# Steady passes of an attention stage as a loop of four on three engines

## The edit

On VectorE, ScalarE and TensorE, passes 6 to 29 become a hardware loop of six iterations of four passes; passes 0 to 5 and 30 to 36 stay written out, and so does all of GpSimd's program. Inside the loop the group number depends on a register, so wait values and addresses of tiles of x do as well. Choosing and ranking move into the loop with register addresses. The best values go to a small tile `bests` first and are copied to `N.best` chunk by chunk. The wait for the constant `earlier` moves to the first logits. `settle` is an increment of a semaphore that nobody waits for.

```diff
+    EARLY, QUAD, QUADS = 6, 4, 6
+    QUADS_END = EARLY + QUAD * QUADS
...
-    def passes(body, first=0, last=LAST):
-
-        for i in range(first, last + 1):
-            body(i // 2, i % 2, i // 2)
+    def passes(eng, body):
+
+        for i in range(EARLY):
+            body(i // 2, i % 2, i, None)
+        with eng.Fori(0, QUADS) as q:
+            for at in range(EARLY, EARLY + QUAD):
+                body(QUAD // 2 * q + at // 2, at % 2, at, q)
+        for i in range(QUADS_END, LAST + 1):
+            body(i // 2, i % 2, i, None)
...
+                if q is not None and at == EARLY:
+                    links["before"] = K.links
+                    K.links = K.PER_QUAD * q + links["before"]
+                if at == QUADS_END:
+                    K.links = links["before"] + K.PER_QUAD * QUADS
+                if LATE < at <= NG + LATE:
                     dve.wait_ge(l_ready, i - LATE)
-                    K.best_of(dve, 2 * (i - LATE - 1), place(i - LATE - 1))
+                    settle(dve, passed)
+                    K.best_of(dve, place(at - LATE - 1), passed)
...
-                if isinstance(i, int) and i in RANKS:
-                    c = RANKS[i]
-                    K.positions(dve, rank_ps, c, FIRST[c], CHUNKS[c])
+                if at in RANKS:
+                    c, n = RANKS[at], CHUNKS[RANKS[at]]
+                    K.positions(dve, rank_ps, c if q is None else q, FIRST[c] if q is None else 2 * QUAD * q, n)
...
-                if i - 1 in CHOOSES:
-                    c = CHOOSES[i - 1]
-                    K.choose(dve, FIRST[c], CHUNKS[c])
-            passes(body)
+                if at - 1 in CHOOSES:
+                    c, n = CHOOSES[at - 1], CHUNKS[CHOOSES[at - 1]]
+                    K.choose(dve, FIRST[c] if q is None else 2 * QUAD * q, n)
+            passes(dve, body)
...
-                    if RANKS[i] == 0:
-                        pe.wait_ge(earlier_made, 1)
-                        pe.wait_ge(R.later_loaded, 16 * R.later)
-                    K.rank_matmuls(pe, rank_ps, RANKS[i], CHUNKS[RANKS[i]])
+                    K.rank_matmuls(pe, rank_ps, c, CHUNKS[RANKS[at]])
...
-            passes(body)
+            passes(pe, body)
...
-        self.step(dve, *[dve.max(self.N.best[:, first + u, :], self.logits[:, t, :]) for u, t in tiles])
+        self.step(dve, *[dve.max(self.bests[:, t, :], self.logits[:, t, :]) for t in tiles])
+        if passed is not None:
+            settle(dve, passed)
...
-        step, N, tiles = self.step, self.N, slice(first, first + n)
-        step(dve, dve.tensor_copy(self.index_f[:, 0:n, :], self.index[:, 0:n, 0:N.top]))
+        step, N, tiles = self.step, self.N, bass.ds(first, n)
+        step(dve, dve.tensor_copy(self.index_f[:, 0:n, :], self.index[:, 0:n, 0:N.top]),
+             dve.tensor_copy(N.best[:, tiles, :], self.bests[:, 0:n, :]))
```

More of the change, by code:

```diff
@@ L324, in _, with body @@
             bias(1)
-            def body(p, k, low):
+            def body(p, k, at):
                 i = 2 * p + k
@@ L329, in body @@
                     bias(i + 2)
-                if k == 1 and low >= 1 and within(i - LATE, NG):
+                if k == 1 and at >= LATE and within(i - LATE, NG):
                     inverse(p - 1)
-                if 2 * low + k >= LATE and within(i - LATE, NG):
+                if at >= LATE and within(i - LATE, NG):
                     second(i - LATE)
@@ L337, in _ @@
                 if i <= LAST:
-                    body(i // 2, i % 2, i // 2)
+                    body(i // 2, i % 2, i)
                 ranked = [FIRST[c + 1] for at, c in RANKS.items() if at < i]
@@ L410, in shares, with keep_logits @@
                                   ALU.mult).then_inc(ao_ready, 1)
-            def keep_logits(r):
+            def keep_logits(r, low):
                 dve.wait_ge(l_done, r + 1)
-                dve.tensor_tensor(K.logits[:, place(r), :], l_ps.rearrange("p (u e) -> p u e", u=2),
+                dve.tensor_tensor(K.logits[:, place(low), :], l_ps.rearrange("p (u e) -> p u e", u=2),
                                   br[:, :].rearrange("p (a e) -> p a e", a=1).broadcast_to([P, 2, E]), ALU.add).then_inc(l_ready, 1)
@@ L434, in _, with body @@
             DEV.second_half(dve)
-            def body(p, k, low):
+            links = {}
+            def body(p, k, at, q):
                 i = 2 * p + k
                 scored, added = within(i, NG), within(i - 1, NG)
-                routed = 2 * low + k >= LATE and within(i - LATE, NG)
-                if LATE < i <= NG + LATE:
+                routed = at >= LATE and within(i - LATE, NG)
+                if q is not None and at == EARLY:
[4 more added lines that the diff above has]
+                if LATE < at <= NG + LATE:
                     dve.wait_ge(l_ready, i - LATE)
-                    K.best_of(dve, 2 * (i - LATE - 1), place(i - LATE - 1))
+                    settle(dve, passed)
+                    K.best_of(dve, place(at - LATE - 1), passed)
                 if within(i + 2, NG):
@@ L466, in body @@
                 if routed:
-                    keep_logits(i - LATE)
-                if i - 1 in CHOOSES:
-                    c = CHOOSES[i - 1]
-                    K.choose(dve, FIRST[c], CHUNKS[c])
-            passes(body)
+                    keep_logits(i - LATE, at - LATE)
+                if at - 1 in CHOOSES:
+                    c, n = CHOOSES[at - 1], CHUNKS[CHOOSES[at - 1]]
+                    K.choose(dve, FIRST[c] if q is None else 2 * QUAD * q, n)
+            passes(dve, body)
             K.starts(dve)
@@ L542, in body @@
                     evacuate(i, 0)
-            passes(body)
+            passes(act, body)
         @block.tensor
@@ L616, in _, with body @@
             proj_xk(1, 1, 0)
-            def body(p, k, low):
+            def body(p, k, at, q):
                 i = 2 * p + k
                 r = i - LATE
-                routed = 2 * low + k >= LATE and within(r, NG)
-                ranks = isinstance(i, int) and i in RANKS
+                routed = at >= LATE and within(r, NG)
+                ranks = at in RANKS
+                c = RANKS.get(at) if q is None else q
                 if within(i, NG):
@@ L643, in body @@
                     if ranks:
-                        pe.wait_ge(K.read, RANKS[i] + 1)
+                        pe.wait_ge(K.read, c + 1)
                     for u in range(2):
@@ L651, in body @@
                     pe.wait_ge(rT_ready, r + 1)
-                    if r == 0:
+                    if at == LATE:
                         pe.wait_ge(R.later_loaded, 16 * R.later)
+                        pe.wait_ge(earlier_made, 1)
                     if needed(r):
@@ L1100, in __init__ @@
         self.nc, self.A, self.R, self.N, self.links = nc, A, R, N, 0
+        self.PER_QUAD = 4 * 4 + 4 + 8
         self.xn_all = sb("xn_all", [P, TILES, N.row])
         self.logits = sb("logits", [P, most, E])
-        self.index = sb("index", [P, most, 8], U32)
+        self.index, self.bests = sb("index", [P, most, 8], U32), sb("bests", [P, most, 8])
         self.index_f = sb("index_f", [P, most, K])
@@ L1188, in begin, with best_of @@
         step(dve, dve.tensor_copy(self.base[:, :], self.start[:, :]))
-    def best_of(self, dve, first, places):
-        tiles = list(enumerate(range(places.start, places.stop)))
-        self.step(dve, *[dve.max(self.N.best[:, first + u, :], self.logits[:, t, :]) for u, t in tiles])
-        self.step(dve, *[dve.max_index(self.index[:, t, :], self.N.best[:, first + u, :], self.logits[:, t, :]) for u, t in tiles])
+    def best_of(self, dve, places, passed=None):
+        tiles = range(places.start, places.stop)
+        self.step(dve, *[dve.max(self.bests[:, t, :], self.logits[:, t, :]) for t in tiles])
+        if passed is not None:
+            settle(dve, passed)
+        self.step(dve, *[dve.max_index(self.index[:, t, :], self.bests[:, t, :], self.logits[:, t, :]) for t in tiles])
     def choose(self, dve, first, n):
-        step, N, tiles = self.step, self.N, slice(first, first + n)
-        step(dve, dve.tensor_copy(self.index_f[:, 0:n, :], self.index[:, 0:n, 0:N.top]))
+        step, N, tiles = self.step, self.N, bass.ds(first, n)
+        step(dve, dve.tensor_copy(self.index_f[:, 0:n, :], self.index[:, 0:n, 0:N.top]),
+             dve.tensor_copy(N.best[:, tiles, :], self.bests[:, 0:n, :]))
         step(dve, *[dve.tensor_tensor(N.hit[:, k, tiles, :], self.over_tiles(self.e_f[:, :], n),
@@ L1391, in _ @@
                     dve.wait_ge(l_ready, G + 1)
-                    K.best_of(dve, CHUNK * CHOSEN_AT[G], slice(0, CHUNK))
+                    K.best_of(dve, slice(0, CHUNK))
                     K.choose(dve, CHUNK * CHOSEN_AT[G], CHUNK)
```

## The program it belongs to

```python
x = x + attention0(layernorm(x), ctx, ctx, padding_mask)   # causal softmax over 64 keys, 16 heads
logits = layernorm(x) @ Wr + br                            # 16 experts
w, idx = top_k(softmax(logits), 2)
x = x + sum_over_chosen(w * (gelu(xt @ W1[e] + b1[e]) @ W2[e] + b2[e]))
x = x + attention1(layernorm(x), ctx)
x = x + one_of_8_experts(layernorm(x)) + shared_expert
```

## The kernel as it stood

| what | before |
|---|---|
| time, median of 3 | 1290.69 us |
| profiled execution | 1292.23 us |
| its span | 1290.5 us |
| PE, PEld busy | 937.4, 773.2 us |
| DVE, ACT, POOL busy | 683.3, 623.2, 523.6 us |
| mean granted TensorE clock | 0.859 |
| instruction packets, queue q8 | 58, 0.95 MB |
| instruction packets, queue q14 | 38, 0.31 MB |

### One profiled run, no edit

One profiled execution on the slowest core, in us unless ns is written; L12 is line 12 of the kernel. 1 busy time (PEld: TensorE's weight loads), 2 busy tenths in 40 slices (PEclk: granted clock), 3 DMA queues, 4 the chain that ended last, 5 costly groups with the idle time before them and its releaser, 6 DMA issues. The chain is left out here.

```text
span 1290.5 us, 28350 instructions
## 1 busy us (share of the span) xinstructions
PE 937.4 (73%) x9347; PEld 773.2 (60%) x9347; DVE 683.3 (53%) x2306; ACT 623.2 (48%) x1336; POOL 523.6 (41%) x651
## 2 busy tenths in 40 slices
PE   2788887878787773099999136666586788768886
PEld 1577665666666562099999024444455788757775
DVE  4677564647464655044443326777773356334443
ACT  1787554646464540066665126776784451112221
POOL 3022524344434345522222644555400335535555
PEclk9899877879687965599999557999996989979998
DMA  4000101010000501333443212222203113243330
GB/s 165 14 14 14 34 18 34 18 34 24 28 28 30 187 20 46 101 122 131 135 132 112 69 42 54 56 62 64 55 14 119 49 53 144 86 129 120 111 111 27
DMA packets 65776, 90.54 MB, mean 70 GB/s; under 512 B 21996, under 2 KB 45936, under 8 KB 65168
## 3 DMA queue, kind: packets, MB, share of 16 engines
q1 hardware_dynamic: 46576, 48.44, 12.4%
q0 software_dynamic: 17664, 40.41, 9.7%
q10 hardware_dynamic: 1440, 0.43, 0.1%
HBM read 52.64 MB, written 37.63 MB: 70 GB/s over the span
## 5 line engine op out<-in xcount | busy, mean ns | idle before, releaser
L747 POOL DMA_INDIRECT a_got<-f_rows_out,f_pos_i x128 | 122.4, 957 | 96.3 <-DVE x_sb L760 61.2
L1160 POOL DMA_INDIRECT f_rows_in<-f0r_xn_all,f_pos_i x128 | 126.0, 984 | 39.1 <-issue 35.6
L595 PE MATMUL a_ps_t<-ident,a_pr 128*128 128x128 f32 x512 | 84.3, 315 | 49.2 <-ACT a_xnT L537 43.5
L512 ACT ACTIVATE a_prT<-a_ps_t 128x512 f32<-128x512 f32 x128 | 71.7, 595 | 98.6 <-PE a_ps_t L595 96.2
L1517 POOL DMA_INDIRECT out<-f1e_y,f1e_ids x80 | 79.4, 993 | 75.2 <-DVE f1e_y L1560 53.2
L595 PEld LDWEIGHTS a_ps_t<-ident,a_pr 128*128 128x128 f32 x512 | 66.8, 161 | 72.0 <-issue 64.3
L392 DVE TENSOR_REDUCE a_mx<-a_ps_s 128x16 f32<-128x1024 f32 x64 | 77.9, 1217 | 38.3 <-PE a_ps_s L580 38.3
L1160 POOL DMA_INDIRECT f_rows_in<-f1r_xn_all,f_pos_i x64 | 62.1, 971 | 87.3 <-DVE f1r_xn_all L1386 37.3
L1520 POOL DMA_DIRECT2D f_rows_out<-f0e_y x80 | 43.3, 541 | 124.5 <-DVE f0e_y L1563 124.5
L609 PEld LDWEIGHTS a_ps_o<-vx,a_prT 128*64 128x64 f32 x2048 | 87.8, 155 | 6.5 <-issue 6.5
L609 PE MATMUL a_ps_o<-vx,a_prT 128*64 128x18 f32 x2048 | 91.2, 227 | 0.3 <-issue 0.3
(11 more groups left out here) (263 smaller groups left out, 2208.7 us busy)
## 6 DMA issues: line engine op xcount, KB each, us to landing
f1e_x<-f_rows_in SPq DMA_DIRECT2D x40, 272.0 KB
f0e_x<-f_rows_in SPq DMA_DIRECT2D x80, 128.0 KB, 2.0
f_rows_out<-f0e_y POOLq DMA_DIRECT2D x80, 128.0 KB, 2.0
a_ctxT<-in_ctxT SPq DMA_DIRECT2D x64, 128.0 KB
f_w<-in_f_w SPq DMA_DIRECT2D x16, 257.0 KB
x_sb<-in_x SPq DMA_DIRECT2D x4, 1024.0 KB, 5.3
f_w<-in_f_w SPq DMA_DIRECT2D x8, 384.0 KB, 6.4
f_rows_in<-f1r_blank SPq DMA_DIRECT2D x9, 272.0 KB
```

The lines of the kernel that those rows point to most:

```text
L512: act.activation(prT[:, u, js, :], ps_t[:, js, :], ACT.Copy).then_inc(t_evac, 1)
L595: last = pe.transpose(ps_t[:, j, :], pr[:, u, 2 * j:2 * j + 2, :].rearrange("p h k -> p (h k)"), ident[:, :])
L747: pool.indirect_dma_start(got[:, n, k, :], None, N.rows_out, bass.IndirectOffsetOnAxis(ap=N.pos_i[:, k, t:t + 1], axis=0)).then_inc(arrive ...
L1160: pool.indirect_dma_start(N.rows_in, bass.IndirectOffsetOnAxis(ap=N.pos_i[:, k, t:t + 1], axis=0), self.xn_all[:, t, :], None).then_inc(se ...
```

## Forecast, written ahead of the run

The prediction took the first attention as bound by a ring through PE, ScalarE and VectorE, with stalls staying: 1290.7 + 8 (register waits and addresses) + 2 (loop returns) = about 1301 us, range 1252 to 1320 us.

## Timing with the edit

The kernel needs nearly the same time, 0.44% more.

The changed kernel takes 1298.39 us against 1292.32 us for the kernel before (medians of 34 runs of each), ratio 1.0044 with a 95% interval of 1.0029 to 1.0059. It is slower, by about 6 us.

The account below looks back on a forecast made before the run.

Parts of the forecast that it names:

- added 10 us: First attention's looped passes: 8 us for register waits and addresses plus some 2 us for returns to the loop's head.
- slower: Whole kernel: slower with chance 0.52, within 0.3% with 0.12, faster by over 0.3% with 0.36.
- The price per pass: 24 looped passes: register waits and addresses cost 0.35 us on the path each, 8 us in all, bounded by 26 us.
- The return to the loop's head: Five returns in the looped passes: at most 1.9 us each, some 2 us in all if mostly hidden.
- one copy: Best values copied once per chunk: together with extra semaphore steps under 1 us in all.
- The stalls stay: Every fourth pass of the first attention, about 23 us: stays, since GpSimd stays unrolled and sends in the same passes.
- The rival forecast: TensorE's streamed code colliding with scattered stores causes stalls; looping saves 64 us against 10 us added, about 1237 us; faster 0.36.

## Looking back

### Why the forecast came out right

**The direction and size.** The forecast added 10 us to a kernel that had taken 1290.69 us and so came to 1301 us; 1298.39 us came, 6.1 us or 0.44% over the kernel before in the same runs (1292.32 us). It gave slower only a chance of 0.52, and its range of 1252 to 1320 us was eleven times as wide as the change. The loss comes from the loop itself: with the 24 passes written out again and all else of the change kept, the kernel took 1293.72 us, ratio 1.0006 (0.9985 to 1.0027).

**The main cause, as far as it is shown.** Call the time from the first to the last addition of a group's output in the first attention the stage; its passes hand work round between TensorE, ScalarE and VectorE, a ring in which the slowest turn sets the pace. The main cause is that VectorE's steps take longer once its waits and addresses come from registers. With GpSimd's indexed stores put behind the passes, so that nothing disturbs them, the stage takes 352.2 us with the loop on all three engines, 352.1 us with it on VectorE alone, and 343.6 us with it on TensorE and ScalarE alone, the three on one chip; the kernel before, on another, took 344.7 us. So in the undisturbed ring the cost is VectorE's alone. Its head, from the logits' addition to the next normalization, takes 1.49 us instead of 0.93 us with the same arithmetic in it. Of the 0.56 us, 0.22 us are there with VectorE written out too (1.15 us, at the added semaphore steps) and cost no time that shows. The other 0.34 us come only with the loop, almost all in the last step before the normalization (0.20 to 0.55 us); the trace has 0.19 us of register operations there that the kernel before doesn't have. VectorE's loop alone is also slower in the kernel as it is timed, 1300.53 us or 1.0071 (1.0044 to 1.0098).

**The price per pass.** The forecast took 0.35 us for each of 24 passes, from idle time before a normalization with register addresses in an already looped stage, or 8 us. That is just what a head gained with the loop, 0.34 us, but not what reached the end. In the undisturbed ring VectorE's loop made the 24 passes 281.6 - 273.1 = 8.5 us longer, on one chip: 2.8 us in the twelve quick passes (i mod 4 = 2 or 3, some 10.2 us each without the loop), 5.3 us in the six that hold the choice of experts and the ranking of a chunk (14.0 us each), 0.4 us in the other six. The mechanism, time from registers on VectorE's path, holds there, but the even spread doesn't, and that the sum fits so well is partly luck. In a quick pass the ring had some 0.36 us of slack, which swallowed most of the 0.56 us; the choice and the ranking, of whose chains of short dependent steps the forecast priced only one copy, grew far more (the ranking from 2.46 to 3.06 us, 0.21 us of it one instruction that took 0.50 instead of 0.29 us). The two errors cancel.

**The return to the loop's head.** The forecast put 2 us on five returns. That term was too big. In the undisturbed ring, with all three loops, the quick passes that begin with a return took 10.42 to 10.50 us, against 10.41 to 10.43 us of the others, at most 0.1 us each or 0.5 us in all. From 110 to 440 us the instruction packets on queue q8 fell from 29 to 3, so TensorE's loop was held and not loaded anew. (With TensorE alone looped it was 4 packets and with VectorE alone looped 28, so q8 brought TensorE's code.) Those 29 packets, of some 16 KB each, were for some 22 passes, which makes about five for the loop's four. The Trainium skill, "Advanced Engine Details and Errata", section "ISA Cache", gives TensorE 128 KB for instructions, and with that the trace agrees. The Trainium skill, "Runtime: NRT & Kernel Launch", section "Instruction fetch mechanics", says that a taken branch to code outside a window of two pages stalls for a fetch. Here, on TensorE, a body of about five pages shows neither the fetches nor such a stall, so the measurement doesn't bear that out.

The DMA view of the kernel before, 110 to 440 us (packets, MB, share of 16 engines):

```profile
q8 instruction: 29, 0.48, 0.6%
```

and of the changed kernel:

```profile
q8 instruction: 3, 0.05, 0.1%
```

**The stalls stay.** The forecast read that the 23 us passes come from GpSimd's indexed stores and not from streamed code, since no instruction packet came in during the first stall. That was right: with 26 of 29 packets gone the pass that took 23.02 us still takes 22.97 us, and with the stores behind the passes it takes 10.2 us in the old kernel with all its code streamed. The rival forecast, 1237 us with the stalls gone, fell with that. The stores' passes cost far more than this change moves: 437.3 against 344.7 us for the stage. They cost twice, since TensorE's granted clock also goes down after a stall: 0.82 against 0.93 on average from 100 to 400 us. The next rows are the kernel before, microsecond by microsecond (busy time of the engines, TensorE's first, then the clock, where 1.00 is 2.4 GHz and 0.50 is 1.2 GHz). From 265 to 267 us TensorE was busy for only 0.65 us of the two, still at 1.00; it was busier in the two microseconds behind, and from 269 us the clock is 0.52 and then 0.50, the lower level:

```profile
265.00:266.00 1.00, 0.56 (x3) 0.13 (x1) 0.56 (x3) 0.00 (x0) 0.99 (x1) 1.00 0.19 66
266.00:267.00 1.00, 0.09 (x1) 0.20 (x3) 0.00 (x0) 0.00 (x0) 0.70 (x1) 1.00 0.19 66
267.00:268.00 1.00, 0.86 (x3) 0.06 (x2) 0.00 (x0) 0.00 (x0) 0.98 (x2) 1.00 0.19 66
268.00:269.00 1.00, 0.66 (x11) 0.27 (x10) 0.00 (x0) 0.00 (x0) 0.01 (x1) 1.00 0.01 0
269.00:270.00 1.00, 1.00 (x9) 1.00 (x6) 0.90 (x1) 0.00 (x0) 0.00 (x0) 0.52 0.00 0
270.00:271.00 1.00, 1.00 (x6) 0.67 (x5) 0.96 (x2) 0.62 (x2) 0.00 (x0) 0.50 0.00 0
```

Taking the stores out of the passes isn't a gain by itself: behind them the 128 stores take from 409.4 us to the start of the last at 572.7 us, where it started at 541.5 us before, and the kernel takes 1333.53 us.

**What stays open.** The costs don't add in the timed kernel. The loop on TensorE and ScalarE alone took 1301.66 us, 1.0065 (1.0032 to 1.0098), and on TensorE alone 1.0078 (1.0047 to 1.0109) on another chip, while all three loops gave 1.0044. With the loop on TensorE and ScalarE the trace puts most of it in the passes that the stores stall (144.9 us for six of them, against 136.8 us with no loop), but each is one trace, the kernel before and the one with no loop differ there by 2 us too, and with TensorE alone looped, on the other chip, the same six took only 133.7 us. Nor do the timed traces show the loss where the undisturbed ring has it: the six passes with ranking went only from 94.4 to 95.2 us with the change (91.9 us with no loop), the twelve with i mod 4 = 2 or 3 from 187.1 to 193.6 us (190.2 us with no loop). Why TensorE's loop costs time beside the stores, and why its cost doesn't add to VectorE's, wasn't found. Nor was the cure shown: with VectorE's search for the best values moved out of the head the two looped passes ahead of the first store took 10.29 and 10.24 us (10.42 us each with the change), but the kernel took 1295.91 us where the one before took 1274.47 us, on a chip where the changed kernel wasn't run. So VectorE's head is shown as the cause in the undisturbed ring; in the timed kernel it is shown only that its loop alone suffices for the loss, as does TensorE's.

### What to carry to other kernels

In the ring that nothing disturbed, a loop with register waits and addresses cost nothing that shows on TensorE and ScalarE (352.2 us for the stage with all three loops, 352.1 us with VectorE's alone), and 8.5 us in its 24 passes on VectorE, whose chain of short dependent steps heads the pass. Price it there, by what each chain gains, the rarer long chains (here the choice and the ranking) by themselves, and take off the slack at the next wait. Before expecting a gain from less streamed code, look whether instruction packets arrive where the engine is idle. And when two parts of a change are timed apart in a stage full of stalls, time them also with the stalls taken out, since here their costs didn't add in the timed kernel.

### What the runs showed of the hardware

- While GpSimd issues indexed row stores (0.96 us each, 1.27 us apart), TensorE gets weight loads one at a time, with idle times of 1.29 us, and ScalarE begins on a projection some 5 us after its last matmul began (280.73 against 275.7 us in the kernel before), when the burst of stores ends. With the stores gone the 23 us passes are gone too. How the stores do this wasn't found.
- A loop of four long passes on TensorE ran with 3 instruction packets in 330 us, where the written-out code took 29, and its return cost at most 0.1 us.
- Register operations of VectorE's loop stand in the trace between two dependent instructions (0.19 us in three of them), and the step from the start of the one to that of the other went from 0.20 to 0.55 us.
- Two chips differ by 1.5% on the same kernel (1294.11 and 1274.47 us), over three times the change's 0.44%, so times and ratios are compared here within one chip.
